# Involution: all nine products of a row on VectorE, two sums of every row on Pool

### What is the reference?

```python
# K = 3, GC = 16 channels a group, G = 16 groups, CR = 64
y = einsum('oc,bchw->bohw', w1, x) + b1
y = depthwise_conv3x3(y, wd) + bd
w = (einsum('oc,bchw->bohw', w2, y) + b2).reshape(B, G, 3, 3, H, W)
for kh in range(3):
    for kw in range(3):                     # nine products, nine terms
        out = out + xp[:, :, :, kh:kh + H, kw:kw + W] * w[:, :, kh, kw][:, :, None]
...
x = x + involution(gn(x))                   # layer 0
x = x + linear_attention(gn(x))             # layer 1, 8 heads, softplus features
```

### What does the change do?

VectorE's second product of a row grows from two taps to three, so that it makes all nine; its copies of the last tap's weights go, and so does Pool's product. Pool adds the product 6 in all four rows of a block, where it did so in two. TensorE then gathers 5 tiles for each half of every row, 40 transposes a block; before it was 5 in rows 0 and 2 and 6 in rows 1 and 3, 44 a block. The semaphores of the removed steps go with them.

```diff
 # Pool, add_products(s, par, r)
-                    pool.wait_ge(w_last_ready, PAIRS * i + 2 * s + r // 2 + 1)
-                    if not first(s, 1):
-                        pool.wait_ge(last_used, ROWS * i + row - 3)
...
-                    nc.gpsimd.tensor_tensor(
-                        prod[:, r, TAPS - 1, :].rearrange("p (g c) -> p g c", c=GC),
-                        w_last[:, r // 2, r % 2, :].unsqueeze(2).to_broadcast([P, GROUPS, GC]),
-                        ring[:, slot, :].rearrange("p (g c) -> p g c", c=GC), ALU.mult).then_inc(last_made, 1)
                     pool.wait_ge(mult_two, ROWS * i + row + 1)
                     if not (first(s, 1) and r < 2):
                         pool.wait_ge(inv_ready, ROWS * i + row - 1)
                     ins = nc.gpsimd.tensor_tensor(sums[:, r % 2, :, :], prod[:, r, 0:KW, :], prod[:, r, KW:2 * KW, :], ALU.add)
-                    if r in SUM_ROWS:
-                        ins.then_inc(sum_two, 1)
-                        pool.wait_ge(mult_done, ROWS * i + row + 1)
-                        pool.wait_ge(sum_two, SUM_COUNT * (NB * i + s) + SUM_ROWS.index(r) + 1)
-                        ins = nc.gpsimd.tensor_tensor(sums[:, r % 2, 0, :], sums[:, r % 2, 0, :], prod[:, r, 2 * KW, :], ALU.add)
-                    ins.then_inc(sum_done, 1)
+                    ins.then_inc(sum_two, 1)
+                    pool.wait_ge(mult_done, ROWS * i + row + 1)
+                    pool.wait_ge(sum_two, ROWS * i + row + 1)
+                    nc.gpsimd.tensor_tensor(sums[:, r % 2, 0, :], sums[:, r % 2, 0, :], prod[:, r, 2 * KW, :],
+                                            ALU.add).then_inc(sum_done, 1)
 # ScalarE, xt_out
                     act.wait_ge(mult_done, ROWS * i + BR * b - 5 + 2 * f)
-                    act.wait_ge(last_made, ROWS * i + BR * b - 7 + 2 * f)
 # VectorE, products(s, par, r)
-                    if r % 2 == 0:
-                        if not first(s, 1):
-                            dve.wait_ge(last_made, ROWS * i + row - 2)
-                        both = ps[:, W_BANK + r // 2, 0:2 * NW].rearrange("p (r n) -> p r n", r=2)
-                        nc.vector.tensor_copy(w_last[:, r // 2, :, :], both[:, :, NW - GROUPS:NW]).then_inc(w_last_ready, 1)
...
-                    multiply(2, 1, KW - 1, (BR * par + r + 1) % RING).then_inc(mult_done, 1)
+                    multiply(2, 1, KW, (BR * par + r + 1) % RING).then_inc(mult_done, 1)
 # TensorE, gather_last(s, par, r)
-                    pe.wait_ge(last_made, ROWS * i + BR * s + r + 1)
...
-                        for k in (2 * KW + 1, 2 * KW + 2) if r in SUM_ROWS else (2 * KW + 1, 2 * KW, 2 * KW + 2):
+                        for k in (2 * KW + 1, 2 * KW + 2):
```

More of the change, by code:

```diff
@@ L44 @@
 ARENA = RING * ROWT + BR * TAPS * CH
-SUM_ROWS = (0, 2)
-SUM_COUNT = len(SUM_ROWS)
 FILLS = BR * HALVES // 4
@@ L108, in two_block_kernel @@
         xn = sb("xn", [P, 2, HALVES, BR, COLS])
-        w_last = sb("w_last", [P, 2, 2, GROUPS])
         y = sb("y", [P, 2, KW, PADW])
@@ L201, in two_block_kernel @@
         w_ready = sem("w_ready")
-        w_last_ready = sem("w_last_ready")
-        last_made = sem("last_made")
         mult_two = sem("mult_two")
```

### What did one profiled run look like?

One profiled execution on the slowest core, in us unless ns is written; L12 is line 12 of the kernel. 1 busy time (PEld: TensorE's weight loads), 2 busy tenths in 40 slices (PEclk: granted clock), 3 DMA queues, 4 the chain that ended last, 5 costly groups with the idle time before them and its releaser, 6 DMA issues.

```text
span 6818.4 us, 146989 instructions
## 1 busy us (share of the span) xinstructions
PE 6507.2 (95%) x43858; PEld 5326.0 (78%) x43858; DVE 5834.9 (86%) x8688; ACT 4311.4 (63%) x8193; POOL 3448.4 (51%) x3076
## 2 busy tenths in 40 slices
PE   4999999999999999999999999999999999999999
PEld 4888678786787867878678786787867878688876
DVE  7988889888898888988889888898788987889876
ACT  3766667666676666766667666675666756667665
POOL 4960369503695036940379404793047930489203
PEclk9999999999999999999999999999999999999999
DMA  3000320004200042000410005100051000500002
GB/s 104 0 3 0 123 84 0 4 0 133 73 0 4 0 142 65 0 4 0 152 55 0 4 0 160 47 0 4 9 161 36 0 4 12 169 25 0 4 9 89
DMA packets 149135, 286.61 MB, mean 42 GB/s; under 512 B 9445, under 2 KB 10474, under 8 KB 148970
## 3 DMA queue, kind: packets, MB, share of 16 engines
q1 hardware_dynamic: 143258, 273.57, 12.5%
q10 hardware_dynamic: 5712, 11.01, 0.5%
HBM read 139.32 MB, written 134.22 MB: 40 GB/s over the span
## 4 chain that ended last, share of the span: by engine, by line
PE 72%; POOL 11%; issue 10%; DVE 3%; DVEq 1%; DMA 1%; POOLq 1%; ACT 1%; SPq 0%; ACTq 0%
PE ps L1097 13%; PE ps L1122 13%; PE ps L1079 10%; POOL place L365 8%; PE ps L1006 8%; PE ps L1157 7%; PE ps L981 5%; PE ps L1168 3%; PE ps L1087 3%; POOL arena L358 3%; PE ps L998 3%; PE ps L960 2%; PE ps L1076 2%; PE ps L969 2%; DVE arena L724 2%
## 5 line engine op out<-in xcount | busy, mean ns | idle before, releaser
L724 DVE TENSOR_TENSOR arena<-ps,arena 128x512 f32<-128x512 f32 (+2 forms) x2176 | 2366.9, 1150 | 1.4 <-issue 1.4
L390 POOL TENSOR_TENSOR arena<-arena 128x512 f32<-128x512 f32 x512 | 650.5, 1271 | 2995.6 <-DVE arena L823 2674.5
L365 POOL TENSOR_TENSOR place<-arena 128x768 f32<-128x768 f32 x1024 | 1868.9, 1825 | 33.3 <-DVE arena L724 30.3
L1097 PE MATMUL ps<-arena 128*128 128x257 f32 x4096 | 978.2, 381 | 4.3 <-DVE arena L796 4.3
L1122 PE MATMUL ps<-X,place 128*128 (+1 forms) x2048 | 935.2, 599 | 0.0
L1006 PE MATMUL ps<-turns,place 128*128 128x128 f32 x6144 | 855.8, 276 | 78.8 <-POOL place L370 40.7
L1079 PE MATMUL ps<-wk_parts,arena 128*128 128x256 f16 x6144 | 815.6, 273 | 0.0
L1097 PEld LDWEIGHTS ps<-arena 128*128 128x128 f32 x4096 | 736.2, 190 | 95.2 <-DVE arena L796 11.5
L1006 PEld LDWEIGHTS ps<-turns,place 128*128 128x128 f32 x6144 | 687.6, 141 | 142.3 <-POOL place L365 92.8
L358 POOL TENSOR_TENSOR arena<-w_last,arena 128x256 f32<-128x256 f32 x1024 | 637.4, 622 | 268.9 <-DVE w_last L716 268.9
L475 ACT ACTIVATE arena<-ps,k_unscale 128x512 f32<-128x512 f32 x512 | 352.0, 687 | 663.4 <-PE ps L1079 627.8
(11 more groups left out here) (129 smaller groups left out, 10241.8 us busy)
## 6 DMA issues: line engine op xcount, KB each, us to landing
out_dram<-X SPq DMA_DIRECT2D x256, 512.0 KB, 3.3
X<-x_in SPq DMA_DIRECT2D x235, 512.0 KB, 4.2
arena<-x_in ACTq DMA_DIRECT2D x21, 512.0 KB, 4.9
X<-arena SPq DMA_DIRECT2D x21, 512.0 KB, 3.6
place<-wqv_in SPq DMA_DIRECT2D x8, 512.0 KB, 3.5
arena<-wk_in SPq DMA_DIRECT2D x1, 256.0 KB
turns<-turns_in SPq DMA_DIRECT2D x1, 192.0 KB
w_s<-w2t_in SPq DMA_DIRECT2D x1, 144.0 KB
```

The source lines that it names most:

```text
L365: ins = nc.gpsimd.tensor_tensor(sums[:, r % 2, :, :], prod[:, r, 0:KW, :], prod[:, r, KW:2 * KW, :], ALU.add)
L390: nc.gpsimd.tensor_tensor(q_sb[:, par, h, :], q_sb[:, par, h, :], q_act[:, par, h, :], ALU.add).then_inc(q_ready, 1)
L724: return nc.vector.tensor_tensor(prod[:, r, lo:lo + n, :].rearrange("p (r k) (g c) -> p r k g c", r=rows, c=GC), ps[:, W_BANK + r // 2, w: ...
L1097: ins = mm(ps[:, KX_BANK + h, 0:XO], k_sb[:, par, t, h * P:(h + 1) * P], xt_sb[:, par, t, :], start=(first(u, 1) and t == 0), stop=(isinst ...
```

### How fast was the old version?

| | whole execution | 1900 to 2050 us, inside an involution |
|---|---|---|
| time | span 6818.4 us, execution 6820.23 us | 150.00 us |
| TensorE busy | 6507.2 us (95%) | 148.64 us |
| VectorE busy | 5834.9 us (86%) | 140.91 us |
| ScalarE busy | 4311.4 us (63%) | 108.97 us |
| Pool busy | 3448.4 us (51%) | 145.69 us |
| granted TensorE clock | 0.987 | 1.00 |

### What happened to the run time?

Run time stayed within half a per cent, up by 0.16%.

The changed kernel takes 6833.10 us, the median of 20 runs (6823.70 to 6839.08), against 6821.07 us (6816.91 to 6825.41, 20 runs) of the kernel before. The ratio is 1.0016, with a 95% interval of 1.0009 to 1.0023: slower by 12 us. The forecast was slower by 59 us.

What follows compares the result with a forecast made beforehand. Pool bounds a block before (11.1 us), VectorE after: 10.45 - 0.2 + 1.07 = 11.3 us, plus 0.05 of stalls, about 11.36. Plus 0.24 us times 256 is about 60 us, giving 6878 us, range 6845 to 6915.

Steps and rivals of the forecast that it cites:

- the direction: Whole kernel: the change makes it slower, 6878 us predicted; chances slower 0.82, within 0.2% 0.10, faster 0.08.
- which engine ends up setting the pace: Involution after the change: VectorE becomes the limit with 11.3 us of work a block; Pool and TensorE get out of the way.
- The forecast block of 11.36 us: Involution block after the change: 11.3 us of VectorE work plus 0.05 us for what is left of the stalls.
- the block before: Involution block before the change: 11.1 us, from 45 VectorE copies in 250 us, two a block; two copy starts say 11.13.
- VectorE's relief: VectorE per block: two copies go, 0.2 us, and stalls of 0.65 us nearly vanish, 0.05 us left.
- four larger products: VectorE per block: four products grow from 512 to 768 elements, 679 to 947 ns, together plus 1.07 us.
- waits: VectorE ahead of its copy: 0.65 us idle a block, about half for TensorE, half for Pool; 0.05 us stays.
- two copies: VectorE per block: two copies removed, about 0.1 us of issue each although each shows 0.185.
- the prediction wrote 0.24: Step of one involution block from before to after: plus 0.24 us, times 256 about 60 us.
- the change acts only in the involution: Whole kernel: only the involution's 256 blocks change; the attention half is untouched.
- the forecast's 256 equal blocks: Involution: 32 blocks of four rows an image, 256 in all, each taken to grow by the same 0.24 us.
- Pool alone set the pace before: Involution before: Pool's 11.2 us of work a block sets the pace; its late sums make TensorE's next weights late.

### Why was the prediction wrong?

Right: the direction, and which engine ends up setting the pace: in 250 us of the changed kernel's involution VectorE has no idle time. The forecast block of 11.36 us (a block is four rows of an image) also lies close to the measured 11.345, but that is luck. The forecast built it from the block before, which it had read 0.16 us too short (11.1 us; it was 11.265), and it sized VectorE's relief 0.19 us too small. In the length of the block the two errors nearly cancel. In the step from one kernel to the other the first drops out, and the second is left.

Wrong, first: how much work and waiting leaves VectorE. The forecast's terms for a block were 1.07 us for four larger products, against 0.60 for waits (0.65, of which it kept 0.05) and 0.20 for two copies. That is a step of 0.27 us, whatever the block before is; the prediction wrote 0.24. The measured step is 0.08 us. The products did grow by 0.27 us each, as was summed. But from the start of an addition to the image to the start of the next product, where the copies and the waits lay, VectorE took 4.24 us in two blocks before and 2.39 after: 0.92 us a block are gone, not 0.80. A copy without a wait in front did cost the 0.10 us of the forecast (0.70 us from addition to product with it, 0.60 without). The copy behind a wait cost 0.19, and the 0.54 or 0.71 us that the trace counts as idle came on top (1.33 and 1.51 us, against 0.60). And one addition in two blocks had come 0.14 us late before, which no longer happens. Together 0.99 us a block went where 0.80 was forecast, which is the 0.19 us between 0.27 and 0.08.

The block before was misread because copies were counted in a window that cut a block at its end, and because the distance between two copies caught the shorter of two kinds of block (11.14 and 11.39 us alternate, as every second one splits a product where the ring wraps). With 11.265 us the forecast's own sum gives 11.53 us for the block after, and the same step. Over 256 blocks the 0.24 us of the forecast were 61 us; the change itself cost 26 (below).

Wrong, second: something outside the blocks moved, and the forecast had said that the change acts only in the involution and leaves the attention alone. In the kernel before TensorE stood 6.6 us ahead of the group norm between the layers in the six images that reach it by the jump back of the image loop, although VectorE's sums (`x_tot`) were ready 2.8 to 2.9 us after its last gather ended, as they were in the two images in which it went on after 3.0. In the changed kernel it stood 3.0 us in all eight. The change did not touch that stage, but it took 86 instructions out of TensorE's program ahead of the loop and so moved the target of the jump. Two runs show that this is the cause. With only 20 transposes added to the start of TensorE's program, while it waits for input, the kernel before falls from 6823.59 to 6803.33 us (ratio 0.9970, interval 0.9958 to 0.9982) and its long waits are gone. With 43 transposes added there, which puts back the 86 instructions, the changed kernel takes 6849.92 us (1.0039 of the kernel before, 1.0025 to 1.0053) and the long waits are back in six images.

So the main cause of the measured 12 us is a sum of two things that partly cancel. The work of the change itself costs 26 us, as the changed kernel with the code moved back shows against the kernel before: VectorE, now filled without a gap, takes 11.345 us for a block that took 11.265, which makes 16 us over the 24 middle blocks of the eight images; and the last four blocks of each image take 43.8 us where they took 42.4, which makes 10. The first four blocks hardly changed, so the forecast's 256 equal blocks were not what ran. Of the 1.4 us at the end (second image), 1.1 lie up to the last product and 0.3 behind it; no run takes them apart. The moved code gives back 14 us between these two comparisons; on the kernel before, the same effect is worth 20 us. Of the 6 us between these two, 4 are in the one profiled execution of the changed kernel the first four blocks of three images, which took 1.4 us longer than in the others; what delayed them was not tried.

What the loop's jump does, as far as the traces tell: TensorE's branch at the end of the image loop (L248) took 3.3 to 3.7 us the six times that it jumped, and 0.08 the seventh time, when it left the loop. With the code moved it took 3.4 to 3.8 us, and in the changed kernel 3.3 to 3.8, so the jump took about as long there. In the second image the branch ended at 1299.8 us with the code moved, the sums at 1299.6, and the group norm's first matmul started at 1300.2; in the changed kernel these were 1308.8, 1309.8 and 1309.9. In the kernel before the branch ended at 1301.8 us and the sums at 1301.9, yet the matmul started only at 1305.4. The packets of `q8 instruction` have 16 KB each (1.36 MB in 83 packets on the page of the kernel before), and they are TensorE's: moving TensorE's code alone made them 77. Around the jump the kernel before loaded three in each of the six images, and with the moved code two. Over the whole execution, each of the three kernels that had six long waits loaded 83 packets, and each of the three without loaded 76 or 77. In the kernel before, the second of the three packets ended 1.2 to 1.5 us ahead of the group norm's first matmul in all six images (in the second image it started at 1303.2 us, took 1.0, and the matmul started at 1305.4). So the long wait ended just behind the second packet. That TensorE waited for it is my guess from these times and is not shown: what a packet held, and where the jump's target lay in it, is in no trace. Whether the 512 KB load of weights that runs in the same microseconds made the wait longer was not tried.

Wrong, third, though it did not enter the sum: that Pool alone set the pace before, with 11.2 us of work in a block. With Pool's product cut to a sixteenth of its size, Pool idled 36 us of 250 ahead of its sums and a block still took 11.18 us, 0.085 less; TensorE showed busy for 150.00 of 150 us, and VectorE waited nearly as long as before, always for TensorE's weights. So Pool was the limit by 0.085 us, with TensorE right behind. In the changed kernel, with the ninth tap left out of VectorE's product, a block takes 11.145 us: a product less on Pool, four transposes less on TensorE and two copies less on VectorE are together worth 0.12 us a block, and the larger product takes 0.20 us. What holds the block at 11.145 us there (TensorE still shows 198 waits for Pool's second sum, 130.8 us in the whole run, and VectorE 0.5 to 0.6 us ahead of a product for TensorE's weights) was not taken apart. Both kernels were timed once; the lengths of the blocks are from their traces.

### What carries over to other kernels?

Judge a forecast by its step and not by where it lands: here the length of the block came out right because an error in the base hid one in the relief. Take the period of a loop over whole turns of its longest cycle, here two blocks, and not from a count in a window. When an instruction behind a wait goes, read from the timeline what lies between its two neighbours, with and without it: here that was 0.10 us for a copy without a wait and 0.19, beside the idle time, for one behind a wait. Before you call one engine the limit, look for the one right behind it; here three engines were busy for some 94% of the time and more, and taking work off one of them bought the distance to the next and no more. And when a change alters the number of instructions in a program with a long loop, compare the waits that have no releaser at the loop's jump before and after: here a difference of 3.3 to 3.5 us a turn (6.3 against 3.0 us, 6.6 against 3.1) belonged to the place of the code, and a few harmless instructions ahead of the loop showed it.

### What was not expected of the hardware?

The place of the code weighed nearly as much as the change. Forty instructions, executed once in a time of waiting, made the kernel before 20 us faster (6823.59 to 6803.33). The change by itself costs 26 us (6823.59 to 6849.92), and 12 were seen because it moved the code as well. The long waits at the jump were 6.3 to 7.1 us in the kernel before and 6.2 to 6.5 in the changed one with its code moved back, the short ones 3.0 to 3.4.
